# The rounding correction of softplus: GpSimd subtracts it in rounds 2 to 6, and ScalarE makes 1+e in one round

### What does this kernel compute?

```python
def ssm_direction(u, x_proj_w, dt_w, dt_b, A_log, D_skip):
    proj = u @ x_proj_w
    dt = jax.nn.softplus(proj[..., :DT_RANK] @ dt_w + dt_b)
    Bm = proj[..., DT_RANK:DT_RANK + D_STATE]
    Cm = proj[..., DT_RANK + D_STATE:]
    A = -jnp.exp(A_log)
    y = selective_scan(u, dt, A, Bm, Cm)
    return y + u * D_skip
```

### What was edited?

GpSimd subtracts c in rounds 2 to 6 (BY_POOL); VectorE keeps rounds 0, 1 and 7. ScalarE makes w in round 3 alone instead of in rounds 1, 3 and 5. VectorE makes w in the others: in rounds 0 to 2 with the one-operand form, from round 4 on as a two-operand addition of a tile of ones. In rounds 1 and 5 VectorE now makes w and c ahead of the addition of max(v, 0). The waits follow: ScalarE and the DMA queue wait for c in several places where they waited for the finished subtraction, and VectorE waits for GpSimd before it writes a buffer of w again.

```diff
@@ -446,7 +447,8 @@
         WIN_LOADS, PAR_LOADS = 9, 28
         MIX_BANKS, SEL_BANK = (7, 5, 6, 7), 4
         DT_BANK = 2
-        BY_ACT = (1, 3, 5)
+        BY_ACT = (3,)
+        BY_POOL = range(2, 7)
         FIRST_BANKS = (0, 0, 0, 1, 0, 1, 0, 1)
 
         c_rows = b_rows
@@ -540,7 +542,7 @@
             sp.wait_ge(s_z, DB * NG)
             load_diagonals(0)
             load_diagonals(1)
-            sp.wait_ge(s_dt, 2 * NG)
+            sp.wait_ge(s_c, 2 * NG)
             sp.wait_ge(s_rset, 1)
             def stage_slow(e):
                 if e:
@@ -639,6 +641,13 @@
                 half = slice(2 * TG * h, 2 * TG * (h + 1))
                 pool.wait_ge(s_lnin, 2 * h + 2)
                 g_.tensor_tensor(resid[:, half, :], resid[:, half, :], ln_in[:, half, :], ALU.add).then_inc(s_res, 1)
+
+            for n in BY_POOL:
+                dt = dt_all[n // 2][n % 2]
+                pool.wait_ge(s_pl, n + 1)
+                pool.wait_ge(s_c, n + 1)
+                g_.tensor_tensor(dt, dt, sp_w[n % SP], ALU.subtract).then_inc(s_fix, 1)
+            pool.wait_ge(s_dt, 3)
 
             def times_u(g, d):
 
@@ -862,10 +871,17 @@
 
                 w, e = sp_w[n % SP], sp_e[n % SP]
                 dve.wait_ge(s_e, n + 1)
+                if n - SP in BY_POOL:
+
+                    dve.wait_ge(s_fix, n - SP - 1)
                 if n in BY_ACT:
                     dve.wait_ge(s_w, BY_ACT.index(n) + 1)
                 else:
-                    st.then(v.tensor_scalar(w, e, 1.0, None, ALU.add))
+                    if n < 3:
+                        st.then(v.tensor_scalar(w, e, 1.0, None, ALU.add))
+                    else:
+                        w_, e_ = (m.rearrange("p a (b c) -> p (a b) c", c=P) for m in (w, e))
+                        st.then(v.tensor_tensor(w_, e_, ones[:].unsqueeze(1).to_broadcast([P, DB * TG, P]), ALU.add))
                 v.scalar_tensor_tensor(w, w, -1.0, e, ALU.add, ALU.subtract).then_inc(s_c, 1)
 
             def add_pos(n):
@@ -899,11 +915,12 @@
                     v.tensor_copy(w_route_sb[:, :, E + DR + 1:RC], ps[0:KC, 1, E:(1 + KT) * E].rearrange("p (k e) -> p k e", k=KT)).then_inc(s_wr, 1)
                 if n not in BY_ACT:
                     add_pos(n)
-                subtract_correction(n)
+                if n not in BY_POOL:
+                    subtract_correction(n)
                 if n in (4, 5):
                     dve.wait_ge(s_dt, n - 3)
                     times_u(n - 4)
-            dve.wait_ge(s_dt, 2 * NG)
+            dve.wait_ge(s_dt, 3)
 
             def scan(i):
 
@@ -1299,7 +1316,8 @@
                     n = 2 * g + d
                     if n >= SP:
 
-                        act.wait_ge(s_dt, n - SP + 1)
+                        act.wait_ge(s_c, n - SP + 1)
+                        act.wait_ge(s_dt, 1)
 
                     if n == 0:
                         act.wait_ge(s_u, NG * DB)
@@ -1392,10 +1410,10 @@
             keep_first_dtu_t(2)
             keep_first_dtu_t(3)
             act.wait_ge(s_bt, NG)
-            act.wait_ge(s_dt, 2 * NG - 2)
+            act.wait_ge(s_fix, 4)
             scale_x(0)
             act.wait_ge(s_dt_ps, 2 * NG * DB)
-            act.wait_ge(s_dt, 2 * NG - 1)
+            act.wait_ge(s_c, 2 * NG - 1)
             for i in range(2):
                 act.wait_ge(s_c_st[i], 32 * NG // 2)
             edges(0)
@@ -1403,7 +1421,8 @@
             for u in range(NU):
                 g, r = divmod(u, UG)
                 if u == 1:
-                    act.wait_ge(s_dt, 2 * NG)
+                    act.wait_ge(s_dt, 3)
+                    act.wait_ge(s_fix, 5)
                     edges(1)
                     act.wait_ge(s_edge, 2)
                 exps(u)
```

More of the change, by code:

```diff
@@ L368, in build @@
         s_dt = sem("dt_ready")
+        s_fix = sem("correction_subtracted_by_pool")
         s_us = sem("u_times_d_ready")
```

### What did one profiled run look like?

One profiled execution on the slowest core, in us unless ns is written; L12 is line 12 of the kernel. 1 busy time (PEld: TensorE's weight loads), 2 busy tenths in 40 slices (PEclk: granted clock), 3 DMA queues, 4 the chain that ended last, 5 costly groups with the idle time before them and its releaser, 6 DMA issues.

```text
span 861.4 us, 16566 instructions
## 1 busy us (share of the span) xinstructions
PE 776.0 (90%) x5996; PEld 690.6 (80%) x5997; DVE 702.4 (82%) x863; ACT 613.2 (71%) x1085; POOL 526.1 (61%) x341
## 2 busy tenths in 40 slices
PE   1899769899989999989999899998988999999990
PEld 0333338799989899988999899997856999999990
DVE  4786999799999899998999999999774555555554
ACT  1566998989999899998999999964322444443422
POOL 6030006899989999979999799992002444444420
PEclk9999979999999999999999999999986999999995
DMA  3323026676786876867858788776630111111106
GB/s 80 83 104 81 7 47 187 135 186 192 185 262 173 206 220 166 233 197 168 242 147 209 210 211 229 176 191 209 211 111 24 46 43 42 43 46 45 42 19 228
DMA packets 86612, 121.33 MB, mean 141 GB/s; under 512 B 47368, under 2 KB 60216, under 8 KB 86552
## 3 DMA queue, kind: packets, MB, share of 16 engines
q1 hardware_dynamic: 75896, 91.59, 35.8%
q0 software_dynamic: 8352, 27.07, 15.2%
q10 hardware_dynamic: 2304, 1.87, 0.6%
HBM read 98.47 MB, written 22.04 MB: 140 GB/s over the span
## 4 chain that ended last, share of the span: by engine, by line
PE 42%; DVE 20%; ACT 19%; POOL 11%; issue 5%; DMA 2%; DVEq 0%; ACTq 0%; SPq 0%; POOLq 0%
PE ps L1557 11%; DVE arena L922 9%; PE ps L1910 9%; ACT arena L1375 8%; POOL arena L669 8%; PE ps L1893 6%; ACT arena L1342 6%; PE ps L1706 4%; PE ps L1898 4%; PE ps L1590 2%; PE ps L1763 1%; POOL arena L646 1%; PE ps L1593 1%; ACT arena L1383 1%; DVE stats L723 1%
## 5 line engine op out<-in xcount | busy, mean ns | idle before, releaser
L669 POOL TENSOR_TENSOR arena<-arena 128x1024 f32<-128x1024 f32 x192 | 394.5, 2361 | 104.8 <-DVE arena L922 102.3
L922 DVE TENSOR_TENSOR_SCAN arena<-arena,ps 128x1024 f32<-128x1024 f32 x192 | 423.9, 2270 | 18.1 <-PE ps L1706 9.4
L1557 PE MATMUL ps<-ident,arena 128*128 128x128 f32 (+2 forms) x2758 | 354.7, 276 | 47.2 <-DVE arena L761 16.4
L1557 PEld LDWEIGHTS ps<-ident,arena 128*128 128x128 f32 (+2 forms) x2758 | 309.2, 142 | 73.5 <-issue 31.9
L1375 ACT ACTIVATE arena<-arena,neg_a 128x510 f32<-128x510 f32 x384 | 241.3, 711 | 0.1
L677 POOL DMA_INDIRECT arena<-x_rows,arena x39 | 37.8, 970 | 147.3 <-DVE arena L1096 67.5
L1706 PE MATMUL ps<-arena,ln_in 128*128 128x128 f32 x672 | 93.1, 280 | 0.0
L1706 PE MATMUL ps<-arena 128*128 128x128 f32 x672 | 90.7, 275 | 0.0
L1706 PEld LDWEIGHTS ps<-arena,ln_in 128*128 128x128 f32 x672 | 85.1, 197 | 0.0
L1910 PE MATMUL ps<-arena,ln_in 128*128 x468 | 82.7, 327 | 0.8 <-DVE arena L1126 0.8
L1706 PEld LDWEIGHTS ps<-arena 128*128 128x128 f32 x672 | 82.6, 192 | 0.0
(11 more groups left out here) (220 smaller groups left out, 872.2 us busy)
## 6 DMA issues: line engine op xcount, KB each, us to landing
arena<-b_rows SPq DMA_DIRECT2D x64, 512.0 KB, 4.3
arena<-ws SPq DMA_DIRECT2D x16, 576.0 KB, 6.4
arena<-wf POOLq DMA_DIRECT2D x16, 576.0 KB, 8.9
arena<-hf POOLq DMA_DIRECT2D x16, 576.0 KB, 9.0
arena<-diagonals_of_b SPq DMA_DIRECT2D x32, 256.0 KB, 4.1
arena<-diagonals_of_b SPq DMA_DIRECT2D x32, 192.0 KB, 4.4
summed_first<-arena SPq DMA_DIRECT2D x8, 576.0 KB, 4.8
summed_second<-arena SPq DMA_DIRECT2D x8, 576.0 KB, 5.7
```

What stands on the lines that cost most here:

```text
L669: g_.tensor_tensor(state[i % STATES], state[i % STATES], c_bc[u % C_BUFS], ALU.mult).then_inc(s_mul, 1)
L922: v.tensor_tensor_scan(o, a, x, 0.0, ALU.mult, ALU.add).then_inc(s_scan, 1)
L1557: return mm(o, src, ident[at:at + parts, at:at + parts], start=start, stop=True, is_transpose=True, skip_group_check=True)
```

### How long did it take before?

| | before |
|---|---|
| median time of 3 runs | 862.23 us |
| the profiled execution's own time | 863.93 us |
| its span | 861.4 us |
| mean granted clock of TensorE | 0.966 |
| VectorE busy, share of the span | 702.4 us, 82% |
| ScalarE busy | 613.2 us, 71% |
| GpSimd busy | 526.1 us, 61% |
| TensorE busy | 776.0 us, 90% |
| GpSimd's six two-operand products of 128 x 1,536 (L646), mean | 3,239 ns |
| from 86.10 to 97.70 us: VectorE, ScalarE, TensorE, GpSimd busy | 11.22, 11.50, 8.31, 0.00 us |
| from 109.00 to 117.00 us: granted clock | 0.79 |
| from 117.00 to 125.20 us: granted clock | 0.67 |
| from 125.20 to 131.50 us: granted clock | 0.50 |

### What happened to the run time?

New time over old: 1.0069, so slower.

The changed kernel takes 869.88 us (median of 20 runs, 867.54 to 873.19) against 864.04 us before (median of 20 runs). The ratio is 1.0069, 95% interval 1.0051 to 1.0087: it is slower by about 0.7%. The profiled execution took 867.54 us, with a span of 865.8 us against 861.4 us.

What follows compares the result with a forecast made beforehand. VectorE and ScalarE, with TensorE's products, bound 81 to 131 us. VectorE: 8.8 us less, 5.1 more, last subtraction 3 us earlier; the diagonals' chain leaves 0.9 us. 862.2 - 0.9 is 861.3, stated as 861.2 us, range 858.2 to 863.9.

Steps and rivals of the forecast that it cites:

- hardly any difference: Whole kernel: 861.2 us against 862.2 us; within 0.3% had a chance of 0.57, faster by over 0.3% 0.30.
- lie beside the path: Between about 81 and 131 us: GpSimd's five subtractions, over 3 us each, were taken not to delay the path.
- its worst case: Before the scans: lower clock in round 7's product, GpSimd slowing VectorE's two-operand steps; 865 us, slower side 0.13.
- The count of VectorE's work: About 81 to 131 us: VectorE loses 8.8 us, gains 5.1 us, relieved by some 3.7 us; last subtraction 3 us earlier.
- The second path: Round 7's product, copy of B, diagonals, TensorE's first x block: scan stage starts 0.9 us earlier, up to 3 us.
- The stated way to the other side: Round 7's product at the lower clock, GpSimd slowing VectorE: diagonals some 3 us later, 865 us; slower side 0.13.

### Why was the prediction wrong?

The forecast was 861.2 us against the 862.2 us then known, hardly any difference, with the range 858.2 to 863.9 us. Measured were 869.88 against 864.04 us, 0.7% slower.

**The main cause.** In these kernels a VectorE instruction with two inputs in SBUF and GpSimd's subtraction never ran together: whichever began second waited for the first to end. From round 3 on every VectorE step but the addition of the positive part from PSUM is of that kind, and VectorE had 0.2 us of idle time in the whole stage before the change. Five of its steps took 2.43, 2.75, 4.46, 4.46 and 4.34 us in place of 1.75 us, 9.7 us in all, more than the 8.8 us of subtractions that had left it. With GpSimd's subtraction cut from 1,536 to 8 elements and nothing else altered, those steps took 1.75 us and the kernel 864.29 us, against 863.8 us before the change in the same set of runs. The Trainium skill, page SBUF — State Buffer, section Who interferes with whom, states this rule: a VectorE instruction with two SBUF inputs contends with a GpSimd instruction that reads SBUF, through ports that the two engines share under an exclusive lock, and the order of issue decides which one blocks. The traces here agree, with 4.46 us beside GpSimd and 1.75 us alone for one and the same instruction.

**The step that failed.** The prediction said that GpSimd's five subtractions "lie beside the path", and let GpSimd slow VectorE's two-operand steps only in its worst case. As data dependences they were beside the path: no VectorE step waited for their results. But as work that cannot run at the same time as VectorE's two-input steps they were on it, for 9.7 us where the forecast's sum had nothing. Their own length was not the error: put at over 3 us, they took 2.90 us when not held.

**The count of VectorE's work was right.** It said that five subtractions removed save 8.8 us, that the forms of 1+e moved to VectorE add 5.1 us, and that with some waiting the last subtraction ends 3 us earlier. With GpSimd's work cut to 8 elements the last subtraction ended 47.8 us after VectorE's first correction began, against 50.2 us before: 2.4 us earlier. With all subtractions back on VectorE, and the 5.1 us left, the first scan came 4.8 us later than before. The moved additions are thus the second half of the account: relieving ScalarE gave back only 0.3 of the 5.1 us that VectorE took on. The changed kernel's first scan came 8.0 us later. Besides 8.8 us removed, 5.1 us added and 9.7 us held, that has 2.2 us more of idle time, mostly one wait of 1.91 us for ScalarE behind a product of 4.17 us at a granted clock of 0.66 (2.81 us at 1.00 before). The forecast had no term for it.

**The second path was roughly right.** It said that the scans also wait for a chain (the product of round 7, ScalarE's copy of B, the diagonals through DRAM, TensorE's first block of scan inputs), and that it would let them start only about 0.9 us earlier. With GpSimd's work cut to 8 elements that first block began 45.7 us after the first correction (46.2 us before), and the fourth scan, which waited 0.93 us for ScalarE, came 1.7 us earlier, still less than VectorE's 2.4 us. The total, 864.29 us, cannot be told from the 863.8 us of before. So without the mutual hold "hardly any difference" is what the runs show.

**The stated way to the other side**, where all that is slower by over 0.3% had a chance of 0.13, was the lower clock in the product of round 7 together with GpSimd slowing VectorE, diagonals 3 us later and 865 us. Both happened: that product took 4.35 us against 2.84 us, and the diagonals were in use 5.9 us later. But it started 6.1 us late because of the held steps, so the clock in it was the smaller part, and VectorE's own chain, not the diagonals, set the first scan.

**Which half lost what.** GpSimd's subtractions alone, with 1+e made by ScalarE in rounds 1, 3 and 5 as before, took 865.91 us (ratio 1.0009, 0.9984 to 1.0034): 8.8 us saved, 8.3 us held. With only the additions moved and all subtractions on VectorE it took 869.27 us (ratio 1.0106, 1.0069 to 1.0142). The form with ones, two SBUF inputs in place of one, did not avoid the hold: it took 4.46 us where the one-operand form beside GpSimd took 3.66 us. Made with one input from PSUM, the same 1+e took 1.75 us beside GpSimd, but the next step, with two SBUF inputs, was then held instead (2.68 us), and the kernel took 867.27 us.

### What carries over to other kernels?

Before work is moved from a full VectorE to GpSimd, look at the inputs of the VectorE steps that will run beside it. In these runs a step with two SBUF inputs was not relieved but made to take turns with GpSimd at GpSimd's pace (2.90 us here for what VectorE does in 1.76 us). Place such GpSimd work beside VectorE steps that read PSUM, or take one operand of the step from PSUM. In a trace the hold is no idle time but a longer instruction, so compare single durations of one form, not busy shares and waits.

### What did the runs show of the hardware?

- The hold is whole, not a slowing: a held step of 1.75 us ended 1.61 or 1.62 us after the GpSimd instruction had ended, in all eleven cases in three kernels (five in the changed one, two with ScalarE's additions kept, four with the input from PSUM).
- It goes both ways, and even a very small GpSimd instruction waits: 8 elements took 0.20 us, and 1.64 us when begun in a VectorE step with two SBUF inputs.
- The one-operand addition from SBUF to SBUF (0.95 us, about half the time of the two-operand one) is held too: 2.94 and 3.66 us. On the same page of the Trainium skill, the same section counts such an operation among those that can take both ports in their faster mode, and this trace agrees.
- VectorE's steps and scans with one input in PSUM are not held: 1.75 us beside GpSimd in the rounds, and a mean of 2,270 ns for the 192 scans both before and after, with GpSimd busy beside them.
- From the last scan to the expert stage single executions took 71.8 to 82.7 us, with granted clocks between 0.59 and 1.00 in stretches of 20 us. This scatter is larger than the effect studied, and a single span says little here.
